# A graph network's summing stage: two subtractions go from GpSimd to VectorE, and the sorting stage keeps its ranks

### Which function is being tuned?

```python
diff = u[col] - u[row]                       # row = src, col = dst
weighted_diff = weights[:, None] * diff
laplacian = segment_sum(weighted_diff, row, num_segments=u.shape[0])
...
edge_index = jnp.stack([src, dst])
h = jnp.maximum(_layernorm(x), 0.0)
x = x + _L0_gnn_ref(h, edge_weight, edge_index)
...                                          # second layer: relational attention over the same edges
```

### What does the change do?

GpSimd's function `lower_parts` goes. VectorE makes the two remainders of the next batch between the three node compares of the current one; those of the first batch come before the loop. In the sorting stage each turn's ranks are kept in an array of their own, the running maximum per turn goes, and one reduction at the end takes the maximum of all. The copy of the ranks becomes a maximum with 0.

```diff
-                nc.gpsimd.tensor_tensor(v[:, 0:n, 1, :], v[:, 0:n, 0, :], high[:, 0:n, 0:M1, 1], ALU.subtract).then_inc(s_second, 1)
-                pool.wait_ge(s_second, batches(k, q) + 1)
-                nc.gpsimd.tensor_tensor(v[:, 0:n, 2, :], v[:, 0:n, 1, :], high[:, 0:n, M1:2 * M1, 1], ALU.subtract).then_inc(s_parts, 1)
...
+                rank = ranks_of[:, i.ds(), :].rearrange("p s t -> p (s t)")
...
-                    nc.vector.tensor_reduce(rank[:], picks, AX_X, ALU.add).then_inc(s_ranked, 1)
+                    nc.vector.tensor_reduce(rank, picks, AX_X, ALU.add).then_inc(s_ranked, 1)
...
-                nc.vector.tensor_copy(rank_now[:], rank[:].unsqueeze(2).broadcast_to([P, TS, 2])).then_inc(s_ranked, 1)
-                nc.vector.tensor_tensor(rank_max[:], rank_max[:], rank[:], ALU.max)
+                nc.vector.tensor_scalar(rank_now[:], rank.unsqueeze(2).broadcast_to([P, TS, 2]), 0.0, None, ALU.max).then_inc(s_ranked, 1)
...
-            steps.done(nc.vector.tensor_reduce(over[:], rank_max[:], AX_X, ALU.max))
+            steps.done(nc.vector.tensor_reduce(over[:], ranks_of[:].rearrange("p s t -> p (s t)"), AX_X, ALU.max))
...
+            def second_part(k, q):
...
+                dve.wait_ge(s_value, batches(k, q) + (1 + 2))
+                nc.vector.tensor_tensor(v[:, 0:n, 1, :], v[:, 0:n, 0, :], high[:, 0:n, 0:M1, 1], ALU.subtract).then_inc(s_second, 1)
+
+            def third_part(k, q):
...
+                dve.wait_ge(s_second, batches(k, q) + 1)
+                nc.vector.tensor_tensor(v[:, 0:n, 2, :], v[:, 0:n, 1, :], high[:, 0:n, M1:2 * M1, 1], ALU.subtract).then_inc(s_parts, 1)
...
-                    for r in range(RUNS):
-                        node_hots(k, q, r)
+                    more = not (last and q + 1 >= BATCHES)
+                    node_hots(k, q, 0)
+                    if more:
+                        second_part(k, q + 1)
+                    node_hots(k, q, 1)
+                    if more:
+                        third_part(k, q + 1)
+                    node_hots(k, q, 2)
...
+                second_part(0, 0)
+                third_part(0, 0)
```

More of the change, by code:

```diff
@@ L312, in gnn_kernel @@
         dst_slots = in_lists("dst_slots", [P, NB], BF16)
-        rank = in_lists("rank", [P, TS], BF16)
-        rank_max = in_lists("rank_max", [P, TS])
+        ranks_of = in_lists("ranks_of", [P, S, TS], BF16)
         over = in_lists("over", [P, 1])
@@ L837, in _ @@
                     edge_turn(0, i)
[L838 to L843, removed]
-                nc.gpsimd.tensor_tensor(v[:, 0:n, 1, :], v[:, 0:n, 0, :], high[:, 0:n, 0:M1, 1], ALU.subtract).then_inc(s_second, 1)
-                pool.wait_ge(s_second, batches(k, q) + 1)
-                nc.gpsimd.tensor_tensor(v[:, 0:n, 2, :], v[:, 0:n, 1, :], high[:, 0:n, M1:2 * M1, 1], ALU.subtract).then_inc(s_parts, 1)
             with pool.If(unfit == 0):
-                with pool.Fori(0, NB) as k:
-                    for q in range(BATCHES):
-                        lower_parts(k, q)
                 pool.wait_ge(s_lapst, 16 * (NB + 1) + FIRST)
@@ L1572, in _ @@
             nc.vector.memset(lapT[:], 0.0).then_inc(s_v, 1)
-            nc.vector.memset(rank_max[:], 0.0).then_inc(s_v, 1)
             nc.vector.memset(later_chunks[:, 0:TS], 0.0).then_inc(s_v, 1)
@@ L1581, in _ @@
             nc.vector.memset(dst_slots[:], 0.0).then_inc(s_v, 1)
-            steps.n += 10
+            steps.n += 9
             steps.done(nc.vector.tensor_tensor(three[:], ident[0:PARTS, 0:M1], ident[0:PARTS, M1:2 * M1], ALU.add))
@@ L1717, in slot_windows @@
                 nc.vector.tensor_scalar(rows, rows, part[:, 0:1], None, ALU.is_equal).then_inc(s_atslot, 1)
+            def second_part(k, q):
+                k, q = of_batch(k, q)
+                n, v, high = BATCH[q][1] - BATCH[q][0], value[q % 3], value_high[q % 3]
+                dve.wait_ge(s_value, batches(k, q) + (1 + 2))
+                nc.vector.tensor_tensor(v[:, 0:n, 1, :], v[:, 0:n, 0, :], high[:, 0:n, 0:M1, 1], ALU.subtract).then_inc(s_second, 1)
+            def third_part(k, q):
+                k, q = of_batch(k, q)
+                n, v, high = BATCH[q][1] - BATCH[q][0], value[q % 3], value_high[q % 3]
+                dve.wait_ge(s_second, batches(k, q) + 1)
+                nc.vector.tensor_tensor(v[:, 0:n, 2, :], v[:, 0:n, 1, :], high[:, 0:n, M1:2 * M1, 1], ALU.subtract).then_inc(s_parts, 1)
             def node_hots(k, q, r):
```

### Where does the old version spend its time?

One profiled execution on the slowest core, in us unless ns is written; L12 is line 12 of the kernel. 1 busy time (PEld: TensorE's weight loads), 2 busy tenths in 40 slices (PEclk: granted clock), 3 DMA queues, 4 the chain that ended last, 5 costly groups with the idle time before them and its releaser, 6 DMA issues.

```text
span 6811.0 us, 161779 instructions
## 1 busy us (share of the span) xinstructions
PE 4431.5 (65%) x62016; PEld 3286.1 (48%) x62016; DVE 4687.6 (69%) x5815; ACT 1635.6 (24%) x7049; POOL 3931.8 (58%) x3626
## 2 busy tenths in 40 slices
PE   1467676777887777566666666666666666666665
PEld 1455555666666666444444444444444444444443
DVE  2999999999999999654545555554545555454554
ACT  2222222666666666200000000000000000000000
POOL 0000000655665555577777777777777777777775
PEclk9788888999999999666666666666666666666666
DMA  4000000222222222200000000000000000000001
GB/s 177 17 5 5 5 5 21 102 101 101 103 99 101 101 101 101 70 14 15 14 14 15 14 15 14 15 14 14 15 14 15 14 15 14 14 15 14 15 14 31
DMA packets 210402, 266.34 MB, mean 39 GB/s; under 512 B 126762, under 2 KB 176891, under 8 KB 207425
## 3 DMA queue, kind: packets, MB, share of 16 engines
q1 hardware_dynamic: 108675, 197.35, 8.4%
q0 software_dynamic: 101680, 68.38, 5.0%
HBM read 230.45 MB, written 35.04 MB: 39 GB/s over the span
## 4 chain that ended last, share of the span: by engine, by line
POOL 40%; issue 28%; DVE 25%; PE 2%; another core or an unknown queue 1%; ACT 1%; DMA 1%; DVEq 0%; POOLq 0%; ACTq 0%; SPq 0%
POOL rows_x L827 40%; DVE node_hot L1726 11%; DVE hot_space L1608 6%; DVE rank L1620 2%; DVE at_slot L1717 1%; DVE sq_space L1617 1%; DVE sq_space L1599 1%; PE bank L1257 1%; DVE rank_max L1624 0%; ACT value L994 0%; PE bank L1348 0%; DVE coef_at L1788 0%; PE bank L1284 0%; PE bank L1244 0%
## 5 line engine op out<-in xcount | busy, mean ns | idle before, releaser
L827 POOL DMA_INDIRECT rows_x<-h,idx x3125 | 2972.5, 951 | 1004.9 <-issue 994.3
L1766 DVE TENSOR_TENSOR pair<-rows_x,bank 128x330 f32<-128x330 f32 x375 | 165.2, 442 | 1756.1 <-PE bank L1298 933.2
L1284 PE MATMUL bank<-key_rows,ident 125*128 125x512 bf16 x1750 | 917.4, 551 | 681.8 <-DVE at_dst L1744 570.6
L1726 DVE TENSOR_TENSOR node_hot<-node_no,node_now 128x2268 bf16<-128x2268 bf16 (+1 forms) x702 | 1333.3, 1951 | 0.0
L844 POOL TENSOR_TENSOR sq_space<-sq_space 128x693 f32<-128x693 f32 x78 | 172.3, 2209 | 1509.9 <-ACT sq_space L994 1509.9
L1284 PEld LDWEIGHTS bank<-key_rows,ident 125*128 (+1 forms) x1750 | 219.6, 130 | 1370.3 <-DVE at_dst L1744 919.3
L1311 PE MATMUL bank<-coef_at,rows_x 128*32 128x119 f32 x6250 | 368.9, 404 | 710.6 <-DVE coef_at L1788 710.6
L1257 PE MATMUL bank<-node_hot,value 128*99 128x324 bf16 x3237 | 557.9, 317 | 206.2 <-DVE node_hot L1726 197.0
L1311 PEld LDWEIGHTS bank<-coef_at,rows_x 128*32 128x32 f32 x6250 | 317.4, 171 | 733.1 <-issue 730.3
L994 ACT ACTIVATE value<-bank,value 128x32 f32<-128x32 f32 x3237 | 592.0, 353 | 155.9 <-PE bank L1244 155.5
L1043 ACT COPY z_sb<-bank 128x476 f32<-128x476 f32 x250 | 134.5, 538 | 2034.0 <-PE bank L1311 2034.0
(11 more groups left out here) (203 smaller groups left out, 6511.9 us busy)
## 6 DMA issues: line engine op xcount, KB each, us to landing
at_slot<-slot_rows SPq DMA_DIRECT2D x195, 672.0 KB, 3.8
rows_x<-h,idx POOLq DMA_INDIRECT x3125, 2.3
at_slot<-slot_rows SPq DMA_DIRECT2D x39, 640.0 KB, 3.8
lap_sums<-node_rows POOLq DMA_DIRECT2D x5, 1633.5 KB, 27.9
nei_sums<-node_rows POOLq DMA_DIRECT2D x5, 1584.0 KB, 40.7
h<-hn SPq DMA_DIRECT2D x2, 1568.0 KB, 5.2
u_window<-u_parts SPq DMA_DIRECT2D x125, 24.8 KB, 1.7
windows<-h_parts SPq DMA_DIRECT2D x125, 24.0 KB, 1.7
```

What stands on the lines that cost most here:

```text
L827: nc.gpsimd.indirect_dma_start(rows_x[:, i.b, t, 0:F], None, h1_dram, bass.IndirectOffsetOnAxis(ap=idx[:, i.b, t:t + 1], axis=0)).then_inc ...
L1284: nc.tensor.matmul(spread_ps[n % 2][0:rows, 0:e - a], ident16[0:S, i.ds()].broadcast_to([S, rows]), key_rows[0:S, q, a:e], start=True, sto ...
L1726: nc.vector.tensor_tensor(node_hot[:, r, 0:n, :].rearrange("p s (m c) -> p s m c", c=2), node_no[:].rearrange("p (m c) -> p m c", c=2).uns ...
```

### How long did it take before?

| | before |
|---|---|
| time, median of 3 | 6813.48 us (6813.42 to 6813.73) |
| profiled execution, its span | 6812.81 us, 6811.0 us |
| busy over the span: TensorE, VectorE, ScalarE, GpSimd | 65%, 69%, 24%, 58% |
| VectorE busy, 260 to 1240 us (sorting) | 952.78 of 980 us |
| VectorE busy, 1300 to 2500 us (summing) | 1200.00 of 1200 us |
| same stretch: TensorE, ScalarE, GpSimd | 937.26, 759.70, 708.08 us |
| granted TensorE clock there | 0.96 |
| one subtraction on GpSimd, 693 elements, means by line and tile | 1.75 to 2.28 us |
| GpSimd's subtractions around 1900 us (start, length) | 1898.42, 1.84; 1904.79, 2.42; 1907.29, 2.32; 1910.89, 1.95; 1912.91, 2.32; 1917.49, 1.34; 1918.91, 1.78 |

### Did it help?

The edit saved 2.2% of the run time.

The kernel after the change takes 6659.80 us (median of 4 runs, 6658.18 to 6663.36) against 6813.57 us before: a ratio of 0.9775, interval 0.9758 to 0.9792, 153.8 us less. The time lies in the range forecast, 25 us above the forecast of 6635 us.

The account below looks back on a forecast made before the run. VectorE was taken to bound the summing stage, without idle time. From 6813 us, 173 for summing and 10 for sorting were subtracted and 5 added for the start wait, giving 6635 us; expected range 6585 to 6700 us.

Parts of the forecast that it names:

- The main cause: Summing stage: GpSimd's two subtractions slow VectorE's compares, three node compares taking 6.13 us instead of 3.75; the change ends this.
- The argument that the slowed compares' means are not their own length: Summing stage: with GpSimd idle, node compares stand 1.25 us apart and a slot compare takes 0.91 us.
- The gain per batch: VectorE in summing: a batch goes from 6.99 to 6.25 us, 0.74 us less, or 173 us over 234 batches.
- The subtraction on VectorE: Summing stage: one subtraction of 693 float32 elements moved to VectorE should cost about 0.80 us, two per batch.
- The new wait for ScalarE's values: Summing stage: should not end last; values take about 7 us after a batch's compares, the subtraction comes about 8.3 us after.
- TensorE, put at some 5.5 us per batch: Summing stage: TensorE's work per batch stays below VectorE's 6.25 us.
- The wait at the start of the stage: Start of summing: waiting for the first values adds about 5 us.
- The sorting part: Sorting stage: maximum operations go and one long reduction is added, counted as 10 us gained.
- 125 running maxima of 0.18 us: Sorting stage: these operations go, a gain, though they partly covered the wait for the rank copy.
- The long reduction at the end: Sorting stage: one added reduction of about 3 us.
- The way to the other side: Summing: compares keep 1.98 us without GpSimd, subtractions add 1.6 us per batch, about 7180 us; chance of slower 0.07.
- The chain from ScalarE to TensorE: Experiments' rival, summing: the gain came from taking GpSimd out of this chain; idle GpSimd work would leave 6660 us; no chance given.

### Why was the prediction right, and where its terms were off?

**The main cause.** The kernel got faster because GpSimd's two subtractions per batch no longer hold up VectorE, which sets the pace of the summing stage before and after (no idle time in either once the stage is under way). Before, a batch took VectorE 6.83 us for one slot compare and three node compares that need 4.54 us when GpSimd rests; after, 6.12 us for the same compares and both subtractions. Two subtractions on GpSimd thus cost VectorE 2.29 us, and on VectorE itself 2 x 0.79 = 1.58 us. The 0.71 us between them, 234 times, are 166 us, and summing shrank by 165 (1606.6 to 1441.4 us). The proof is a run in which GpSimd did subtractions of the same size on a tile nobody uses, beside the changed kernel: summing grew by 530 us, 2.27 us per batch, with nothing waiting for that work, and VectorE again without idle time.

The Trainium skill, in "SBUF — State Buffer", section "Who interferes with whom", names the mechanism: VectorE and GpSimd share a port pair under an exclusive lock, and a VectorE instruction with two SBUF inputs contends with a GpSimd instruction that reads SBUF. The runs agree with it in what they can show: with the idle subtractions on GpSimd the starts of the two engines' instructions alternated, each GpSimd subtraction costing VectorE 1.14 us, and node compares and VectorE's own subtractions alike were held up (0.87 to 2.02 us for a subtraction). The slot compare, which reads one large operand, was held up too (0.91 to 1.94 us in the kernel before), so two large inputs are not needed for it. No run shows the ports or the lock themselves.

**The argument that the slowed compares' means are not their own length** was right: it read a spacing of 1.25 us while GpSimd rested, and this is the spacing of node compares of that shape in the kernel after.

**The gain per batch** was forecast as 6.99 - 6.25 = 0.74 us and measured as 6.83 - 6.12 = 0.71. Both ends were too long, by 0.16 and 0.13 us. The first was summed from busy times, in which the records still overlap by some 0.08 us where one line gives way to another, twice a batch. In the second, 0.9 us for the slot compare was a recorded length (0.83 from start to start), the subtractions were 0.01 too long each, and the shorter instructions in some batches were not counted. That the two errors nearly cancelled is luck. A rate is read from starts.

**The subtraction on VectorE** was put at 0.80 us, from an addition of 4875 float32 elements in 5.24 us. Measured: 0.79 us from start to start. By size alone that addition gives 693 / 4875 x 5.24 = 0.74 us; the rest was added without a row, and came out.

**The new wait for ScalarE's values** was argued not to end last. Right: once the stage is under way VectorE shows no idle time. TensorE, put at some 5.5 us per batch, was busy for 976.59 of 1200 us, or 4.98 us per batch, and so stayed below VectorE as well. The wait at the start of the stage was put at 5 us; from the first slot compare to the first node compare it went from 7.85 to 9.55 us, 1.7 us more.

**The sorting part** was the step that failed, and nearly all of the 25 us by which the forecast was low: a gain of 10 us was counted, and a loss of 13 measured (the first slot compare of the summing stage starts at 1198.43 us after 1185.50). With the sorting stage put back and the summing part kept, it started at 1183.82 us, against 1198.15 and 1198.59 us in two kernels with the new sorting on the same chip. Two things were wrong. First, 125 running maxima of 0.18 us were taken as a gain, though the forecast saw that they covered a wait. They covered it entirely: leaving the maximum out of the kernel before changed the time by a factor of 0.9998 (0.9988 to 1.0008), and from rank copy to slot compare it is 0.24 us either way. Second, the forecast did not see that the reduction now writes to an address that changes with the turn. In the 122 turns of the loop the reduction starts 0.81 us after the product before it, where it was 0.71; 0.10 us per turn is some 12.5 us. In the last three turns, outside the loop, where the address is fixed, it is 0.70 us in the same trace. Those 122 turns alone have a register operation of 57 ns on the reduction's line, which the kernel before lacks, so that working the address out takes the time is likely; it is read from the traces, not tried by itself. The copy that reads the ranks at the same changing address starts no later (1.23 and 1.32 us after the reduction in the loop's two turns, against 1.24 and 1.33 us before). The long reduction at the end was forecast right (3.41 us), but a shorter wait for the flag that follows hid most of it: 0.99 us instead of 3.74.

**The way to the other side**, compares that keep their mean of 1.98 us without GpSimd, did not happen: 1.32 us. The chain from ScalarE to TensorE was no cause either; VectorE had no idle time before, and idle work on GpSimd that stands in no chain brought the loss back. With one of the subtractions left on GpSimd the summing stage took 1534 us, between before and after, and there a chain did cost time: 0.27 of the 0.40 us per batch above the kernel after were VectorE's wait for GpSimd's result.

### What carries over to other kernels?

Where VectorE sets the pace and GpSimd works beside it in SBUF, price GpSimd's instructions by what they take from VectorE: find a stretch where GpSimd rests, read the spacing of the same VectorE instructions there, and compare. Here the work moved paid because VectorE's own 0.79 us was less than the 1.14 us that it lost per subtraction. And a small instruction between a write and the wait for it can be free: removing the running maximum gained nothing here, and keeping its input at a changing address for later went with 0.1 us more per turn.

### What did the runs show of the hardware that was not expected?

- VectorE's float32 subtraction, too, is held up by GpSimd's: 2.02 us beside 0.87, in the run with idle work on GpSimd.
- GpSimd's records lengthen as well. In the run with idle work its first subtraction after a pause is recorded from 1898.30 us for 5.56 us, and up to 1902.63 us VectorE keeps the pace that it has when GpSimd rests (starts at 1899.38, 1900.63, 1901.38 and 1902.63 us); later ones take 1.86 and 2.32 us.
- A tensor reduction in a loop with an output address that changes with the turn began 0.1 us later than with a fixed one (0.81 us after the instruction before it, against 0.71 and 0.70 us), with a register operation of 57 ns on its line.
- Recorded lengths can differ at the same pace. With the summing part alone, node compares have 1.53 us in the records and subtractions 1.07, where the whole change has 1.32 and 0.86; from start to start both kernels take 1.25 and 0.79 us, and summing takes 1441.4 us in both. The difference grows within the one trace: its node compares have 1.33 us at 1193 us and 1.68 us on the mean from 2400 to 2500 us. The timeline of the kernel with the summing part alone:

```profile
1911.14 1.53 DVE L1727 TENSOR_TENSOR node_hot<-node_no,node_now 128x2268 bf16<-128x2268 bf16 x1
1912.39 1.07 DVE L1718 TENSOR_TENSOR value<-value 128x693 f32<-128x693 f32 x1
1913.18 1.53 DVE L1727 TENSOR_TENSOR node_hot<-node_no,node_now 128x2268 bf16<-128x2268 bf16 x1
```
